# Attention and routed experts: the projections' PSUM bank is emptied one step earlier

**Profiler page.** The page is one execution under the profiler, slowest core; times in us unless marked ns, Lnnn a source line. Parts: engine busy times, 40 slices in busy tenths (PEclk is TensorE's granted clock), DMA queues, the critical chain, the costliest instruction groups (busy, mean ns, idle before and its releaser), DMA issues. The chain is left out here.

```text
span 2725.2 us, 40707 instructions
## 1 busy us (share of the span) xinstructions
PE 2272.3 (83%) x11366; PEld 1358.5 (50%) x11366; DVE 1782.0 (65%) x3507; ACT 1541.9 (57%) x2620; POOL 1506.3 (55%) x1515
## 2 busy tenths in 40 slices
PE   3888888897888888888888888888888798999891
PEld 2444445444444444444444444444344467987780
DVE  4555566666666566666666666666667676688884
ACT  4556555655565656565555555565556244776660
POOL 2554454466546664666466547655665550067776
PEclk9999999999989998999899999999899899999995
DMA  9433332211111111111111111111110636799994
GB/s 349 144 115 112 112 120 99 89 53 41 55 44 55 41 55 43 56 54 56 44 55 39 55 47 57 39 52 48 67 50 29 228 112 206 240 312 325 325 321 144
DMA packets 163061, 305.84 MB, mean 112 GB/s; under 512 B 19762, under 2 KB 99058, under 8 KB 160114
## 3 DMA queue, kind: packets, MB, share of 16 engines
q1 hardware_dynamic: 134706, 235.40, 25.1%
q0 software_dynamic: 24576, 67.14, 7.5%
q10 hardware_dynamic: 3520, 0.27, 0.1%
HBM read 172.99 MB, written 129.76 MB: 111 GB/s over the span
## 5 line engine op out<-in xcount | busy, mean ns | idle before, releaser
L1160 POOL TENSOR_SCALAR e<-e 128x1024 f32<-128x1024 f32 x512 | 539.1, 1053 | 773.5 <-ACT e L1067 759.6
L1067 ACT ACTIVATE e<-scores 128x1024 f32<-128x1024 f32 x512 | 523.9, 1023 | 405.6 <-PE scores L896 355.8
L1307 DVE TENSOR_TENSOR e_acc<-e_acc,e 128x1024 f32<-128x1024 f32 x320 | 392.5, 1227 | 436.0 <-POOL e L1160 435.9
L896 PE MATMUL scores<-q_t,k_t 64*128 64x512 f32 x3072 | 506.1, 435 | 14.5 <-issue 10.2
L948 PE MATMUL ps_o<-e,v 128*64 128x512 f32 x2048 | 498.5, 607 | 0.3 <-ACT v L1102 0.3
L1056 ACT ACTIVATE k_sw<-ps_k 32x512 f32<-32x512 f32 x512 | 301.1, 588 | 262.3 <-PE ps_k L909 254.8
L896 PEld LDWEIGHTS scores<-q_t,k_t 64*128 64x128 f32 x3072 | 254.9, 189 | 330.5 <-issue 190.5
L909 PE MATMUL ps_k<-ctx_t,wqk 128*128 128x512 f32 x768 | 261.9, 486 | 169.0 <-DVE q_t L1326 165.4
L1912 POOL DMA_INDIRECT more<-results_in_blocks,index x256 | 246.7, 964 | 248.6 <-DMA results_in_blocks<-more 165.7
L909 PEld LDWEIGHTS ps_k<-ctx_t,wqk 128*128 128x128 f32 x768 | 164.9, 224 | 229.0 <-DVE q_t L1326 191.0
L1148 POOL DMA_INDIRECT rows_in_blocks<-room,r_index_now x192 | 242.5, 1263 | 41.0 <-issue 39.6
(11 more groups left out here) (293 smaller groups left out, 3511.6 us busy)
## 6 DMA issues: line engine op xcount, KB each, us to landing
rows_in_blocks<-room SPq DMA_DIRECT2D x16, 2560.0 KB, 11.7
x_nat<-rows_in_blocks SPq DMA_DIRECT2D x160, 256.0 KB
results_in_blocks<-more SPq DMA_DIRECT2D x80, 512.0 KB
wqk<-wqk_pairs SPq DMA_DIRECT2D x65, 512.0 KB, 3.6
wv<-wv_quads SPq DMA_DIRECT2D x17, 1024.0 KB, 5.4
x_nat<-in_ctx SPq DMA_DIRECT2D x9, 1024.0 KB, 8.0
wo<-in_L_xattn_Wo SPq DMA_DIRECT2D x66, 128.0 KB, 3.6
down_all<-in_L_ffn_down_w SPq DMA_DIRECT2D x16, 512.0 KB, 6.6
```

The lines of the kernel that those rows point to most:

```text
L896: mm = pe.matmul(scores[:, hh * N:(hh + 1) * N], k_t[rows, att, kp, c * P:(c + 1) * P], q_t[rows, att, qp, :], start=(part == 0), stop=(pa ...
L1067: act.activation(e[:, c % 4], scores[:], ACT.Exp, scale=SCALE).then_inc(s_exp, 1)
L1160: pool.tensor_scalar(e[:, c % 4], e[:, c % 4], EXP_HI, EXP_LO, ALU.min, ALU.max).then_inc(s_clip, 1)
L1307: dve.tensor_tensor(e_sum[:] if c == 0 else e_acc[:], e[:, 0] if c == 2 else e_acc[:], e[:, tile % 4], ALU.add).then_inc(s_sum, 1)
```

**Old kernel.**

| | before |
|---|---|
| median of 3 runs, us | 2724.73 |
| profiled execution's own time, us | 2726.92 |
| its span, us | 2725.2 |
| PE busy, us (share of the span) | 2272.3 (83%) |
| VectorE busy | 1782.0 (65%) |
| ScalarE busy | 1541.9 (57%) |
| GpSimd busy | 1506.3 (55%) |
| PE busy between 1200 and 1700 us | 424.73 of 500 |
| granted TensorE clock between 1200 and 1700 us | 0.94 |

**Computes.**

```python
lat = layer_norm(layernorm(x), g, b)
ctx = layer_norm(ctx_1024, g, b)
q = heads(lat @ Wq)
k, v = split(heads(ctx @ Wkv))
k = apply_rope(k, cos, sin)            # x1*cos - x2*sin, x2*cos + x1*sin
attn = clip(q @ k.T * 64**-0.5, -11, 11)
out = softmax(attn) @ v
x = x + tanh(g_xattn) * (out @ Wo + bo)
x = x + tanh(g_ffn) * routed_and_shared_experts(layernorm(x))
```

**Change tried.** Within a pair's 8 steps, several statements stand at another place. On TensorE the keys of step 0 go ahead of the output product of the pair before. On ScalarE the copy of ps_o and the logarithm stand ahead of the exponential of step 2, the queries' copy goes from step 3 to step 2, the keys' copies from step 4 to 3 and from the next pair's step 0 to step 7, and the swaps of half 1 take steps 4 and 5 instead of 4, 5 and 6. On GpSimd the keys' sum goes from steps 3 and 7 to 2 and 6, ahead of the clip. On VectorE the cosine and sine products go from steps 2 and 7 to 1 and 5, the queries' remainder from 4 to 3 (ahead of the division), the keys' remainders from 5 to 4 and from the next pair's step 1 to its step 0. The instructions themselves are the same.

```diff
# TensorE, step
                 if attend:
                     score_tile(g, att, c)
-                if c == 0 and exists(g - 3):
-                    pe.wait_ge(s_on, 2 + (g - 1) * 2 + 2)
-                    pe.wait_ge(s_add, 2 + (g - 1) * 2 + 1)
-                    for i in range(2):
-                        mm = pe.matmul(ps_y[:, i, :], o_n[:, (2 + i) * P:(3 + i) * P], wo[:, att], start=True, stop=True)
-                    mm.then_inc(s_out, 1)
...
                 if project and c == 2:
                     project_queries(g, jj)
+
+                if c == 0 and exists(g - 3):
+                    pe.wait_ge(s_on, 2 + (g - 1) * 2 + 2)
+                    pe.wait_ge(s_add, 2 + (g - 1) * 2 + 1)
+                    for i in range(2):
+                        mm = pe.matmul(ps_y[:, i, :], o_n[:, (2 + i) * P:(3 + i) * P], wo[:, att], start=True, stop=True)
+                    mm.then_inc(s_out, 1)
# ScalarE
-            SWAP = {0: (0, 0, 1), 1: (0, 2, 3), 4: (1, 0), 5: (1, 1, 2), 6: (1, 3)}
+            SWAP = {0: (0, 0, 1), 1: (0, 2, 3), 4: (1, 0, 1), 5: (1, 2, 3)}
# ScalarE, step
-                if attend:
-                    act.wait_ge(s_scores, g * 8 + c + 1)
-                    act.wait_ge(s_pv, g * 4 + c // 2)
-                    act.wait_ge(s_sum, g * 7 + SUM_READ[c])
-                    act.activation(e[:, c % 4], scores[:], ACT.Exp, scale=SCALE).then_inc(s_exp, 1)
-                if attend and c == 0:
-                    act.wait_ge(s_turned, 1 + g * 2)
-                    act.activation(k_t[:, 1 - jj, 0, N:S], k_c[:], ACT.Copy).then_inc(s_khi, 1)
                 if c == 2 and tail:
                     act.wait_ge(s_pv, g * 4 + 1)
                     act.wait_ge(s_on, 2 + g * 2)
                     act.activation(o_raw[:], ps_o[:], ACT.Copy).then_inc(s_oraw, 1)
                     act.wait_ge(s_den, 1 + g + 1)
                     act.activation(r_den[:], y_flat, ACT.Ln).then_inc(s_log, 1)
+                if attend:
+                    act.wait_ge(s_scores, g * 8 + c + 1)
+                    act.wait_ge(s_pv, g * 4 + c // 2)
+                    act.wait_ge(s_sum, g * 7 + SUM_READ[c])
+                    act.activation(e[:, c % 4], scores[:], ACT.Exp, scale=SCALE).then_inc(s_exp, 1)
+                if project and c == 2:
+                    act.wait_ge(s_q, g + 1)
+                    act.activation(q_t[:, jj, 0], ps_k[:], ACT.Copy).then_inc(s_qe, 1)
                 if c == 3 and tail:
                     act.wait_ge(s_log, g + 1)
                     act.activation(r_den[:], r_den[:], ACT.Exp, scale=-1.0).then_inc(s_seed, 1)
-                if project and c == 3:
-                    act.wait_ge(s_q, g + 1)
-                    act.activation(q_t[:, jj, 0], ps_k[:], ACT.Copy).then_inc(s_qe, 1)
-                if project and c == 4:
-                    act.wait_ge(s_turned, 1 + g * 2 + 1)
-                    act.activation(k_t[:, jj, 0, 0:N], k_c[:], ACT.Copy).then_inc(s_khi, 1)
+                if project and c in (3, 7):
+                    half = c // 4
+                    act.wait_ge(s_turned, 1 + g * 2 + half + 1)
+                    act.activation(k_t[:, jj, 0, half * N:(half + 1) * N], k_c[:], ACT.Copy).then_inc(s_khi, 1)
# GpSimd, step
+                if project and c in (2, 6):
+                    half = c // 4
+                    pool.wait_ge(s_sin, g * 2 + half + 1)
+                    pool.tensor_tensor(k_c[:], k_c[:], k_sw[:], ALU.add).then_inc(s_turned, 1)
                 if attend:
                     pool.wait_ge(s_exp, 2 + g * 8 + c + 1)
                     pool.sem_inc(s_seen, 1)
                     pool.tensor_scalar(e[:, c % 4], e[:, c % 4], EXP_HI, EXP_LO, ALU.min, ALU.max).then_inc(s_clip, 1)
-                if project and c in (3, 7):
-                    half = c // 4
-                    pool.wait_ge(s_sin, g * 2 + half + 1)
-                    pool.tensor_tensor(k_c[:], k_c[:], k_sw[:], ALU.add).then_inc(s_turned, 1)
# VectorE, step
-                if c == 1 and attend:
+                if c == 0 and attend:
                     dve.wait_ge(s_khi, g * 2)
                     dve.tensor_tensor(k_t[:, 1 - jj, 1, N:S], k_c[:], f32(k_t[:, 1 - jj, 0, N:S]), ALU.subtract
                                       ).then_inc(s_klo, 1)
-                if project and c == 5:
-                    dve.wait_ge(s_khi, g * 2 + 1)
-                    dve.tensor_tensor(k_t[:, jj, 1, 0:N], k_c[:], f32(k_t[:, jj, 0, 0:N]), ALU.subtract
-                                      ).then_inc(s_klo, 1)
                 if (attend and c >= 2) or (tail and c == 0):
...
-                if project and c in (2, 7):
+                if project and c == 4:
+                    dve.wait_ge(s_khi, g * 2 + 1)
+                    dve.tensor_tensor(k_t[:, jj, 1, 0:N], k_c[:], f32(k_t[:, jj, 0, 0:N]), ALU.subtract
+                                      ).then_inc(s_klo, 1)
+                if project and c in (1, 5):
                     half = c // 4
...
+                if project and c == 3:
+                    dve.wait_ge(s_qe, g + 1)
+                    dve.tensor_tensor(q_t[:, jj, 1], ps_k[:], f32(q_t[:, jj, 0]), ALU.subtract).then_inc(s_qlo, 1)
                 if c == 3 and tail:
...
-                if project and c == 4:
-                    dve.wait_ge(s_qe, g + 1)
-                    dve.tensor_tensor(q_t[:, jj, 1], ps_k[:], f32(q_t[:, jj, 0]), ALU.subtract).then_inc(s_qlo, 1)
```

**After the run.** New time over old: 0.9341, so faster.

The changed kernel took 2545.84 us (median of 4 runs, 2543.25 to 2550.73) beside 2725.23 us (4 runs) for the kernel before: ratio 0.9341, 95% interval 0.9319 to 0.9363. It is 179 us faster.

The account below looks back on a forecast made before the run. TensorE, the busiest engine in attention, was taken to wait mostly for one PSUM bank. Of 255 us of waits, 50 stay and 50 become exponential waits, so about 155 us go: 2570 us, range 2520 to 2640 us.

Parts of the forecast that it names:

- this wait: TensorE, second half of the keys: idle 165.4 us for the queries' remainder, which moved up would come about 2.5 us earlier.
- The cosine product: TensorE: the queries' 62.9 us wait for it goes, as it moves ahead of a 1.23 us sum on VectorE.
- The part of the remainder's wait that stays: GpSimd adds key halves (1.78 us) ahead of a clip, leaving 0.8 us of the keys' wait per pair, 50 us.
- The output product: TensorE: its 26.9 us wait for the bank of the results is hidden behind the keys' 1.65 us.
- Waits turned into waits for the exponential: TensorE reaches score tiles earlier; a quarter of the rest, 50 us, turns into the scores' waits for the exponential.
- The other side: ScalarE: copies and logarithm delay the third exponential 1.2 us per pair, late clip keeps bank waits; 77 us added, 2800 us; slower 0.07.
- the three waits of the prediction: TensorE's waits for the queries' remainder (165.4 us), the cosine product (62.9 us) and the results' bank (26.9 us), 255 us together.

**Why the prediction was right, and which of its terms were not.**

The main cause of the gain is one statement: VectorE takes the queries' remainder in step 3, right behind a sum, instead of in step 4 behind the division and the next sum. With this statement alone moved in the kernel before, the time was 2518.71 us (ratio 0.9248), and the second half of the keys waited 13.6 us for the bank instead of 165.4. With it alone put back in the changed kernel, the time was 2794.77 us, slower than before. The prediction, 2570 us with 2520 to 2640, held the measured 2545.84 us, and it named this wait first and for this reason; but its other terms were off, some to either side, so that its closeness is in part luck. Two of its readings were off as well, with little weight: it added the output product's wait from a part of the span to the other two from the whole of it (with the whole span's 33.5 us the sum is 262 us and not 255), and a pair took 32.1 us and not some 28.

**The cosine product.** The prediction counted the queries' wait for it, 62.9 us, as removed and so as gained. It was removed (5.6 us left) but in the change as made it bought nothing: this is the step that failed. The instructions of the keys that were moved one step up to get there made the remainder late. With these alone moved, the kernel took 2880.64 us, 5.9% more than before, with 291.1 us of waiting for the remainder. Conversely, with the queries' copy and remainder moved, the copy of ps_o and the logarithm with them, and nothing of the keys, it took 2510.47 us, 35 us less than the whole change, with 63.0 us of the cosine wait still there. One price the prediction put at nothing: with the cosine product a step up, VectorE waits for ScalarE's swaps ahead of it, 269.3 us over the span where it had been 5.4, and what is queued behind it on VectorE comes later.

**The part of the remainder's wait that stays.** The prediction gave 50 us and held GpSimd's sum of the keys' halves, now ahead of the clip, responsible; 97.3 us stayed. Putting that sum behind the clip, and nothing else, took the time from 2545.84 to 2489.11 us and the wait to 55.9 us. So the named mechanism is shown, and its 41.4 us of this wait are near the 50; it costs about 57 us of time. The other 55.9 us the prediction put at nothing. By the trace of that kernel, 38.0 us of them stand behind VectorE's own work: it is busy with the router's instructions up to the sum ahead of the remainder, though the clip was done over 3 us earlier. The remaining 17.9 us still stand behind a late clip. That the cosine products a step up are what puts VectorE behind would fit its waits for the swaps; no run put them back alone, so this is not shown.

**The output product.** Its wait was counted as hidden behind the keys. That held in the main: with this order alone the product waited 1.8 us instead of 33.5, and the kernel took 1.1% less, some 28 us; in the whole change 12.7 us of its wait were left.

**Waits turned into waits for the exponential.** The prediction set 50 us aside for them. The scores' wait for the exponential grew by 16.6 us over the whole span (116.5 to 133.1). The other side that it described, exponentials held back by 1.2 us in each pair through the copies and the logarithm ahead of them, did not come: with the queries' remainder alone moved the kernel took 2518.71 us (0.9248 of before), and with the copies and the logarithm moved too 2510.47 us (0.9228), no more.

**The clock.** The prediction had no term for it. TensorE was busy 39.9 us less with the same multiplications, at a mean granted clock of 0.960 instead of 0.943. With the remainder alone moved it was busy 75.4 us less (2272.3 - 2196.9), at 0.980. Busy time times mean clock is 2143 us both before and after, and 2153 us with the remainder alone moved, so the clock accounts for nearly all of these differences. A long idle stretch of TensorE can be paid twice, once while it lasts and once in the multiplications behind it: after a wait of 3.54 us six of them took 2.93 us, where six at the full clock take 1.65. Of the 64 groups of six for the second half of the keys, 41 took over 2 us before, 19 after the change, and 1 with the remainder alone moved.

Put together, the three waits of the prediction fell by 146.2 us over the whole span (165.4 + 62.9 + 33.5 before, 97.3 + 5.6 + 12.7 after) and the busy time by 39.9; their sum, 186.1 us, is near the 181.1 us by which the span fell. The forecast of 155 us came near it since too little remaining wait on the one side, and too much for the exponential and no clock on the other, offset one another.

**What to carry to other kernels.**

Where engines work in program order and hand each other buffers, look for the one statement that frees the buffer and move it ahead of whatever its engine waits for in between; moving the whole chain with it can put new work in front of another feeder and lose more than it wins. The fastest kernel measured here was the whole change with GpSimd's sum put behind the clip, 2489.11 us (0.9140 of before); it took 21 us less than the one with only the queries' instructions moved, and it also has the keys ahead of the output product. Before an instruction goes ahead of another one (here a sum ahead of a clip), follow who waits for the one that is pushed back. And look at the granted clock behind long idle stretches of TensorE: what they cost is not their length alone.

The Trainium skill ("TensorE: Matmul & The Clock Gate", "Architectural detail: the array is 16× 32×32, not 1× 128×128") says that ScalarE and VectorE take their queues strictly in order and that TensorE can pull weight loads ahead of multiplications. The traces agree on the order: the remainder stood behind a sum that waited 3.84 us, and TensorE did no other multiplication in the 3.54 us for which the keys waited.

**What had not been expected of the hardware.**

Not the time of the waits alone but what came after them differed. In the changed kernel a wait of 1.59 us was followed by a granted clock of 0.50, 1.2 GHz, and 2.69 us for six key multiplications; in the kernel before, the six after a wait of 2.14 us took 1.65 us, and after one of 2.13 us in another pair 2.83 us. So the clock does not fall after each wait, nor does the length of the wait alone decide it, and its price was read from the busy time as a whole: for the same 11366 multiplications it ran from 2187.4 us (only the queries' copy and remainder, the copy of ps_o and the logarithm moved; mean granted clock 0.980) to 2324.2 us (only the keys' instructions moved; 0.910), 137 us apart in kernels that keep TensorE busy for 81 to 89% of the span.
